# A graph layer on one core: more single-row reads on two queues, three loads per block, and the sums evicted by VectorE

## The edit

Groups read row by row rise from 9 to 13 on SyncE and from 10 to 14 on ScalarE, at evenly spaced places; their addresses are loaded 32 at a time instead of 16. A block's window sums come in three loads instead of nine, each over all 512 window rows, into slots of 150 columns a direction; the second weights are laid out to match. Placement and all steps behind it come two groups later. Two groups' sums go out in one store, with four eviction buffers instead of three, up to the last 16 groups. The radial attributes are loaded for four groups at once instead of two. The sums are evicted by VectorE, after the next group's first product, instead of by ScalarE.

```diff
-NROW = 9
-RB = 16
-NACT = 10
-RA = 16
+NROW = 13
+RB = 32
+NACT = 14
+RA = 32
+LATE = 2
+SLOT = 150
...
-            every = B[r0 * 8 * C:(r0 + 128 * NCH) * 8 * C].rearrange("(c p x) -> p c x", p=128, x=8 * C)
-            SP.dma_start(Z[:, j % 2, :, 0:C], every[:, :, 0:C]).then_inc(s_z[j % 2], 16)
-            for c in range(NCH):
...
-                SP.dma_start(z[:, C:C + 192].rearrange("p (k c) -> p k c", k=3), r[:, 1:4, C:C + 64]
-                             ).then_inc(s_z[j % 2], 16)
-                SP.dma_start(z[:, C + 192:448].rearrange("p (k c) -> p k c", k=3),
-                             d.rearrange("p (k c) -> p k c", k=3)[:, :, 0:32]).then_inc(s_z[j % 2], 16)
+            z = Z[:, j % 2, :, :].rearrange("p n (k c) -> p (n k) c", c=SLOT)
+            for to, of in pieces_of(z, r0 * 8 * C, 128 * NCH):
+                SP.dma_start(to, of).then_inc(s_z[j % 2], 16)
...
+        def pieces_of(z, o, n):
+            def rows(at, step, width):
+                return bass.AP(tensor=B.tensor, offset=o + at, ap=[[8 * C, n], [step, 3], [1, width]])
+            return ((z[:, :, 96:SLOT], rows(0, 53, SLOT - 96)), (z[:, :, 0:64], rows(3 * C, 2 * C, 64)),
+                    (z[:, :, 64:96], rows(3 * C + 64, 2 * C + 32, 32)))
...
-                for j in at(g, 2):
+                for j in at(g, 2 + LATE):
                     place(j, g)
...
             def store(g):
+                if g < NSP and g % 2 == 0:
+                    return
+                k = stores(g + 1) - 1
+                n = 2 if g < NSP else 1
+                h = g + 1 - n
                 SP.wait_ge(s_e, g + 1)
-                if g >= 2:
-                    SP.wait_ge(s_out[g % 2], 16 * (g // 2))
-                SP.dma_start(B[g * 128 * 2 * C:(g + 1) * 128 * 2 * C].rearrange("(p c) -> p c", c=2 * C), E[:, g % 3, :]
-                             ).then_inc(s_out[g % 2], 16)
+                if k >= 2:
+                    SP.wait_ge(s_out[k % 2], 16 * (k // 2))
+                SP.dma_start(B[h * 128 * 2 * C:(g + 1) * 128 * 2 * C].rearrange("(q p c) -> p q c", q=n, c=2 * C),
+                             E[:, h % 4:h % 4 + n, :]).then_inc(s_out[k % 2], 16)
...
-            def evac_sum(g):
-                AC.wait_ge(s_o, g + 1)
-                if g >= 3:
-                    AC.wait_ge(s_out[(g - 3) % 2], 16 * ((g - 3) // 2 + 1))
-                AC.activation(E[:, g % 3, :], bank[5 + g % 2][:, 0:2 * C], ACT.Copy).then_inc(s_e, 1)
...
+            def evac_sum(g):
+                V.wait_ge(s_o, g + 1)
+                if g >= 4:
+                    k = stores(g - 3) - 1
+                    V.wait_ge(s_out[k % 2], 16 * (k // 2 + 1))
+                V.tensor_copy(E[:, g % 4, :], bank[5 + g % 2][:, 0:2 * C]).then_inc(s_e, 1)
...
                     weigh(g, u)
-                for j in at(g, 6):
+                    if u == 0 and g:
+                        evac_sum(g - 1)
+                for j in at(g, 6 + LATE):
                     residual(j, True)
```

More of the change, by code:

```diff
@@ L51, in raws, with apart @@
     ready = due(n_nodes, n_edges)
-    free = [ready[j] + 6 for j in range(nt - 1) if ready[j + 1] - ready[j] >= 8 and ready[j] + 13 < ng]
+    free = [ready[j] + 6 + LATE for j in range(nt - 1) if ready[j + 1] - ready[j] >= 8 and ready[j] + 13 + LATE < ng]
     n = min(NRAW, len(free) // 3)
     return [(free[i * len(free) // n], free[i * len(free) // n] + 6) for i in range(n)]
+def apart(wanted, taken, ng):
+    out = []
+    for g in wanted:
+        near = sorted(range(max(g - 12, 12), min(g + 13, ng - 1)), key=lambda h: (abs(h - g), h))
+        out += [h for h in near if all(abs(h - k) >= 4 for k in list(taken) + out)][:1]
+    return out
 def single(n_nodes, n_edges):
@@ L60, in single @@
     raw = [g for k, g in raws(n_nodes, n_edges)]
-    n = min(NROW, len(raw))
-    some = [raw[(i + 1) * len(raw) // n - 1] + 15 for i in range(n)] if n else []
-    return [g for g in some if g < ng - 1]
+    return apart([(2 * i + 2) * (ng - 16) // (2 * NROW) for i in range(NROW)], raw, ng) if raw else []
 def single_act(n_nodes, n_edges):
@@ L69, in single_act, with side_by_side @@
     raw = [g for k, g in raws(n_nodes, n_edges)]
[L70 to L73, removed]
+    taken = raw + single(n_nodes, n_edges)
+    return apart([(2 * i + 2) * (ng - 16) // (2 * NACT + 1) for i in range(NACT)], taken, ng) if raw else []
+def side_by_side(n_nodes, n_edges):
+    nt, ng = plan(n_nodes, n_edges)
+    ready = due(n_nodes, n_edges)
+    return (ready[-1] >= ng and reach(n_nodes, n_edges)[-1] == G * ng and ng - 5 <= ready[-2] <= ng - 3
+            and ready[-3] + 5 + LATE <= ng - 3)
 def build(nc, a, n_nodes, n_edges):
@@ L92, in build @@
     EPS = 1e-5
-    ZW = 608
+    ZW = C + 3 * SLOT
     LAST = -(-n_edges // 128) - (NG - 1) * G
@@ L140, in build @@
         iota = sb("iota", [128, 128])
-        step8 = sb("step8", [128, 1])
+        step8 = sb("step8", [128, NCH + 1])
         bl = sb("bl", [128, 704])
-        w1s = sb("w1s", [48, 100])
+        w1s = sb("w1s", [112, 100])
         w2 = sb("w2", [100, 192])
@@ L171, in build @@
         bas = R[:, NG * G:2 * NG * G].bitcast(i32).rearrange("p (g t) -> p g t", t=G)
-        ea = sb("ea", [48, 3, GE])
+        ea = sb("ea", [112, 2, GE])
         e4 = sb("e4", [128, 2, EC, G, 4])
         hs = sb("hs", [100, 4, GE])
-        E = sb("E", [128, 3, 2 * C])
-        NZ = 2 * NCH * 448
+        E = sb("E", [128, 4, 2 * C])
+        ZP = 3 * SLOT
+        NZ = 2 * NCH * ZP
         ZD = sb("ZD", [128, NZ + 2 * NCH * 128])
@@ L495, in main_weights @@
             V.wait_ge(s_b, 48)
-            V.tensor_scalar(pos[:, :, :], pos[:, :, :].bitcast(i32), step8[:, 0:1], None, ALU.add).then_inc(s_pos, 1)
+            last = 1 if side_by_side(n_nodes, n_edges) else 0
+            for c in range(NCH):
+                m = V.tensor_scalar(pos[:, 0:NT - last, c], pos[:, 0:NT - last, c].bitcast(i32), step8[:, c:c + 1], None,
+                                    ALU.add)
+            if last:
+                m = V.tensor_scalar(pos[:, NT - 1, :], pos[:, NT - 1, :].bitcast(i32), step8[:, NCH:NCH + 1], None,
+                                    ALU.add)
+            m.then_inc(s_pos, 1)
         stats(0)
@@ L571, in build @@
         L = NT - 1
-        PAIR = ready[L] >= NG and ends[L] == G * NG and NG - 5 <= ready[L - 1] <= NG - 3 and ready[L - 2] + 5 <= NG - 3
-        lead = [max(ready[L - 2] + 4, -(-(ends[L] - SPAN + 16 * (c + 1)) // G)) for c in range(NCH)]
+        PAIR = side_by_side(n_nodes, n_edges)
+        NSP = max(NG - 16, 0) // 2 * 2
+        lead = [max(ready[L - 2] + 4 + LATE, -(-(ends[L] - SPAN + 16 * (c + 1)) // G)) for c in range(NCH)]
         def apart(j, placed):
@@ L587, in turned @@
             return zt[:, q, :]
+        def pieces_of(z, o, n):
[3 more added lines that the diff above has]
+                    (z[:, :, 64:96], rows(3 * C + 64, 2 * C + 32, 32)))
         def load_chunk(e, c, part):
             o = ((ends[L] - SPAN) * WIN + 128 * c) * 8 * C
[L591 to L600, removed]
+            z = Z[:, L % 2, c, :].rearrange("p (k c) -> p k c", c=SLOT)
+            to, of = pieces_of(z, o, 128)[part]
+            e.dma_start(to, of).then_inc(s_zc[c], 16)
         def place_chunk(c):
@@ L605, in place_chunk @@
                 PE.wait_ge(s_D, L + 1)
-            m = PE.matmul(bank[0][:, 0:448], D[:, L % 2, c, :], Z[:, L % 2, c, :], start=c == 0, stop=c == NCH - 1)
+            m = PE.matmul(bank[0][:, 0:ZP], D[:, L % 2, c, :], Z[:, L % 2, c, :], start=c == 0, stop=c == NCH - 1)
             if c == NCH - 1:
@@ L635, in load_nodes @@
                 SP.wait_ge(s_t5, j - 1)
-            SP.dma_start(z[:, 160:320], r[:, 0, :]).then_inc(s_z[j % 2], 16)
-            SP.dma_start(z[:, 320:512].rearrange("p (k c) -> p k c", k=3), r[:, 1:4, 0:64]).then_inc(s_z[j % 2], 16)
+            y = z[:, C:ZW].rearrange("p (k c) -> p k c", c=SLOT)
+            SP.dma_start(y[:, :, 96:SLOT], bass.AP(tensor=A.tensor, offset=j * 128 * 4 * C, ap=[[4 * C, 128], [53, 3], [1, 54]])
+                         ).then_inc(s_z[j % 2], 16)
+            SP.dma_start(y[:, :, 0:64], r[:, 1:4, 0:64]).then_inc(s_z[j % 2], 16)
             for k in range(3):
-                SP.dma_start(z[:, 512 + 32 * k:544 + 32 * k], r[:, 1 + k, 64 + 32 * k:96 + 32 * k]
-                             ).then_inc(s_z[j % 2], 16)
+                SP.dma_start(y[:, k, 64:96], r[:, 1 + k, 64 + 32 * k:96 + 32 * k]).then_inc(s_z[j % 2], 16)
         def places(j, i):
@@ L658, in place @@
                 PE.wait_ge(s_ro, 5 * n)
-            PE.wait_ge(s_z[j % 2], 16 * (2 * NCH + 1) * (j // 2 + 1))
+            PE.wait_ge(s_z[j % 2], 48 * (j // 2 + 1))
             PE.wait_ge(s_D, j + 1)
@@ L663, in place @@
             for c in range(NCH):
-                m = PE.matmul(bank[7][:, 0:448], D[:, j % 2, c, :], Z[:, j % 2, c, :], start=c == 0, stop=c == NCH - 1)
```

(131 more changed lines are left out.)

## What the kernel has to compute

```python
h = relu(layernorm(x))
x0, x1 = h[:, :64], h[:, 64:].reshape(N, 32, 3)
y0, y1 = (x0 @ W_l1_0 / 8)[src], (einsum('nud,uw->nwd', x1, W_l1_1) / sqrt(32))[src]
w = relu(edge_attr_10 @ W_fc1 / sqrt(10)) * sqrt(2) @ W_fc2 / 10   # radial net; w0..w3: 64, 64, 32, 32 columns
...
m0 = w0 * y0 * e0                     # e0, e1: the four edge attributes
m1 = (w1 * y0)[:, :, None] * e1[:, None, :]
m2 = (w2 * e0)[:, :, None] * y1
m3 = w3 * einsum('eud,ed->eu', y1, e1) / sqrt(3)
s0, s1, s2, s3 = (segment_sum(m, dst, N) / 4 for m in (m0, m1, m2, m3))
out = x + concat(x0 @ W_si0 + 0.5 * (s0 @ W_l2_00 + s3 @ W_l2_10) / sqrt(96),
                 einsum(x1, W_si1) + 0.5 * (s1 @ W_l2_01 + s2 @ W_l2_11) / sqrt(96))
```

## Baseline

| what | value |
|---|---|
| median of 3 runs | 3967.04 us |
| profiled execution, its own time | 3966.32 us |
| its span | 3962.3 us |
| TensorE (PE) busy | 3394.2 us, 86% |
| GpSimd (POOL) busy | 2976.5 us, 75% |
| VectorE (DVE) busy | 2054.9 us, 52% |
| ScalarE (ACT) busy | 1065.9 us, 27% |
| mean busy share of the DMA engines | 5 tenths in nearly every slice |
| granted TensorE clock, mean | 0.825 |

### Profiler output for the unedited kernel

The page is one execution under the profiler, slowest core; times in us unless marked ns, Lnnn a source line. Parts: engine busy times, 40 slices in busy tenths (PEclk is TensorE's granted clock), DMA queues, the critical chain, the costliest instruction groups (busy, mean ns, idle before and its releaser), DMA issues.

```text
span 3962.3 us, 77504 instructions
## 1 busy us (share of the span) xinstructions
PE 3394.2 (86%) x17464; PEld 1970.9 (50%) x17464; DVE 2054.9 (52%) x7426; ACT 1065.9 (27%) x2487; POOL 2976.5 (75%) x3151
## 2 busy tenths in 40 slices
PE   5788888888888989888889888888888888889988
PEld 4454444455444545444445554544455444545544
DVE  7454555455455545555455554555455455545554
ACT  5222222222222222222222222222222222222222
POOL 6777777777777777777777777777777777777776
PEclk8788888788778887888888888888788788878788
DMA  9555555555555555555555555555555555555554
GB/s 319 145 145 144 135 153 137 145 137 150 137 143 142 144 137 145 141 146 147 139 147 142 145 137 145 137 146 141 145 140 150 145 136 153 137 145 138 145 145 125
DMA packets 736220, 582.35 MB, mean 147 GB/s; under 512 B 399802, under 2 KB 659918, under 8 KB 735374
## 3 DMA queue, kind: packets, MB, share of 16 engines
q1 hardware_dynamic: 571872, 309.23, 27.3%
q0 software_dynamic: 151056, 258.05, 26.4%
q10 hardware_dynamic: 12830, 10.05, 0.9%
HBM read 421.90 MB, written 155.04 MB: 146 GB/s over the span
## 4 chain that ended last, share of the span: by engine, by line
POOL 46%; issue 17%; DMA 16%; PE 11%; DVE 8%; ACTq 1%; ACT 0%; SPq 0%; DVEq 0%; POOLq 0%
POOL R L845 45%; DMA R<-l_table,src 15%; DVE R L1086 4%; PE bank L664 4%; PE bank L1165 3%; DVE R L1083 3%; PE bank L1178 2%; PE bank L1155 2%; POOL ZD L280 1%; ACTq L1014 1%; DMA raw_rows<-ZD 0%; PE bank L707 0%; DMA x<-in_xp 0%; PE bank L687 0%; ACTq L1011 0%
## 5 line engine op out<-in xcount | busy, mean ns | idle before, releaser
L845 POOL DMA_INDIRECT R<-l_table,src x3063 | 2895.7, 945 | 934.1 <-issue 838.0
L1083 DVE TENSOR_TENSOR R<-bank,R 128x256 f32<-128x256 f32 x1574 | 664.9, 422 | 1774.5 <-DMA R<-l_table,src 1165.3
L1165 PE MATMUL bank<-w,hs 100*128 100x192 f32 x6446 | 1477.2, 376 | 84.1 <-DVE R L1086 79.2
L1165 PEld LDWEIGHTS bank<-w,hs 100*128 100x128 f32 x6446 | 1231.6, 220 | 470.2 <-issue 437.1
L1178 PE MATMUL bank<-R 128*32 128x320 f32 x6448 | 720.3, 523 | 382.0 <-DVE R L1086 375.5
L1086 DVE TENSOR_TENSOR R<-bank,R 128x192 f32<-128x192 f32 x3148 | 961.6, 347 | 0.0
L955 ACT ACTIVATE E<-bank 128x320 f32<-128x320 f32 x806 | 352.3, 437 | 2233.6 <-PE bank L1178 1394.4
L1155 PE MATMUL bank<-ea,w1s 10*100 10x512 f32 x1612 | 541.6, 753 | 10.1 <-DMA ea<-in_ea_p 9.3
L949 ACT ACTIVATE hs<-bank 100x512 f32<-100x512 f32 x806 | 435.7, 594 | 252.4 <-PE bank L1155 251.5
L1178 PEld LDWEIGHTS bank<-R 128*32 128x32 f32 x6448 | 147.7, 116 | 613.6 <-issue 611.8
L664 PE MATMUL bank<-ZD 128*128 128x448 f32 x776 | 421.7, 700 | 20.8 <-issue 20.8
(11 more groups left out here) (113 smaller groups left out, 855.1 us busy)
## 6 DMA issues: line engine op xcount, KB each, us to landing
s_tiles<-E SPq DMA_DIRECT2D x806, 160.0 KB
lone_act<-l_table ACTq DMA_DIRECT2D x5120, 0.6 KB
R<-l_table,src POOLq DMA_INDIRECT x3063
psc<-l_table SPq DMA_DIRECT2D x2560, 0.6 KB
ea<-in_ea_p SPq DMA_DIRECT2D x403, 96.0 KB
ZD<-s_tiles SPq DMA_DIRECT2D x392, 96.0 KB, 2.4
H<-l_table SPq DMA_DIRECT2D x2048, 0.6 KB
ZD<-s_tiles SPq DMA_DIRECT2D x97, 320.0 KB
```

Of the source, the lines that this page charges most:

```text
L845: PL.indirect_dma_start(out=Y[:, g % NB, t, :], out_offset=None, in_=T, in_offset=bass.IndirectOffsetOnAxis(ap=src[:, k:k + 1], axis=0),). ...
L1083: V.tensor_tensor(p[:, :, :, 0:64], w[:, :, 0:128].rearrange("p t (s c) -> p t s c", s=2), y[:, :, 0:64].unsqueeze(2).to_broadcast([128, n ...
L1165: m = PE.matmul(b[:, o * 192:(o + 1) * 192], hs[:, g % 4, t * 128:(t + 1) * 128], w2[:, :], start=True, stop=True, skip_group_check=True)
```

## On the chip

New time over old: 0.9927, so faster.

The changed kernel took 3940.02 us (median of four runs, 3935.55 to 3941.26) against 3967.69 us before: 27.7 us less, a ratio of 0.9927 with a 95% interval of 0.9912 to 0.9943. The forecast was 3927 us with a range of 3917 to 3948 us. So the direction and the range held, while 12 of the 40 us that the forecast counted on did not come. The profiled execution took 3939.58 us, its span was 3935.8 us.

A forecast was written before the change was run, and what follows sets the result against it. GpSimd's issue of gathers was taken to bound the kernel: 32 fewer at 1.250 us give 40.0 us, so 3967 - 40 = 3927 us, with the other changes fitting beside it; range 3917 to 3948 us.

The forecast's parts named there:

- The gathers bound the kernel at 1.250 us each, and 32 of them are worth 40.0 us.: GpSimd's gather issue, first gather to last: eight more row groups remove 32 gathers, and the end comes 40.0 us nearer.
- The eviction fits on VectorE.: VectorE: the sums' eviction, 437 ns on ScalarE, takes about 0.43 us for 320 columns and fits between pairs of gathers.
- The sum of 2.0 us out of 2.5: VectorE between two pairs of gathers, 2.5 us apart: 0.42 + 2 x 0.35, 0.43 and 0.48 for windows make 2.0 us.
- The extra rows on ScalarE and SyncE stand against fewer loads and stores.: ScalarE loses the eviction, gains about three row transfers a group; SyncE has fewer loads and stores, some two and a half more rows.
- The later placement only moves work by two groups.: Placement of blocks: coming later, it only moves work by two groups; no time was given to it.
- The strongest way to slower: SyncE falls behind, and the wait for stores holds VectorE, near 4025 us.: Eviction on VectorE: store waits, 3.7 us a block, net 1 us over 98 blocks, end near 4025 us; slower overall 0.07.

## Afterwards

### Why the prediction was right in direction and 13 us too low

The main cause of the gain: eight more groups of edges are read row by row, so GpSimd issues 32 gathers fewer, at 1.250 us each, 40.0 us in all. With the number of row groups alone put back to 9 and 10, the changed kernel took 3969.1 us, not measurably other than before. The main cause of the shortfall: the rows fill the issuing queues of SyncE and ScalarE, compute falls six buffers behind in places, and GpSimd waits 10.1 us for a buffer. With the single-row transfers replaced by four plain copies a group, that wait was gone and the kernel took 3929.8 us, while the load on the DMA engines, averaged over the span, stayed nearly the same.

That the measured time still fell into the range was in part luck. The prediction gave no worth to the later placement and to the fewer loads, so its sum gives 3927 us for the added row groups without them too; with the row groups alone added to the kernel before, the time was 4208.6 us.

Over the kernels with 3031 gathers the time follows GpSimd's wait for a buffer nearly one for one. The wait is the sum of its gaps that a product of VectorE ended, less 0.305 us each, the ordinary gap between two gathers:

| kernel | waiting, us | time, us |
|---|---|---|
| the change, four plain copies a group in place of the single rows | 0 | 3929.8 |
| the change | 10.1 | 3940.0 |
| the change, eviction back on ScalarE | 14.2 | 3945.6 |
| the change, block loads cut into nine | 38.0 | 3965.8 |
| the change, without the later placement | 232.7 | 4163.1 |
| the kernel before with the 13 and 14 row groups alone | 282.5 | 4208.6 |

Point by point:

- *The gathers bound the kernel at 1.250 us each, and 32 of them are worth 40.0 us.* Right. A gather is 945 ns and the ordinary gap 0.305 us before and after. This term was sized well, but the prediction let it pass whole to the end.
- *The eviction fits on VectorE.* Right. It took 486 ns instead of the 0.43 us that I scaled from a wider copy. The sum of 2.0 us out of 2.5 was too high: it counted the eviction and the windows for each pair of tiles, and they come once a group of two pairs (806 evictions against 1558 first products). With 9 and 10 groups of rows and the eviction on VectorE no gap of GpSimd exceeded 0.3 us, and with it back on ScalarE the changed kernel took 3945.6 us instead of 3940.0, so it was not the reason for the missing 12 us. The Trainium skill (DMA: Bandwidth & Descriptors, "SWDGE vs HWDGE vs iDMA") says that GpSimd writes the descriptors of its gathers into SBUF state that VectorE locks it out of during its 2-port perf mode. The trace shows no such cost here: with 806 copies more on VectorE a gather still takes 945 ns. Whether these copies, which read PSUM, use that mode no run shows.
- *The extra rows on ScalarE and SyncE stand against fewer loads and stores.* This is the step that failed: I counted transfers and gave them no time. (The count itself is 4 x 512 / 806 = 2.5 more rows a group on each of the two, not about three on ScalarE.) In the trace ten rows in a run take 3.19 us of ScalarE's queue, 0.32 us each, so 512 are about 163 us of issue for one group, and a load of 32 addresses stops a queue for 2.3 us more on ScalarE and 2.2 us on SyncE (medians). Fourteen groups on ScalarE are then about 2800 us of issue, thirteen on SyncE about 2580 us. On average that still fits, beside ScalarE's 748.3 us of activations, into the 3800 us between the first gather and the last, but ScalarE's timeline shows its activations standing in line behind its rows: the activation of the weights' first layer waited up to 9.6 us at a time and 893.4 us in total that the profile puts down to issue, and never so with four plain copies a group. A block's loads stood behind SyncE's rows. Of the shortfall 10.1 us of GpSimd's waiting are this term; the first gather came 1.4 us later and 1.6 us more lay between the last gather and the end, which no run separates from scatter. The Trainium skill (DMA: Bandwidth & Descriptors, "Issuing engines are not separate DMA queues") says that starting DMAs from several engines saves only the sequencer's time of starting them, "which is usually small relative to the DMA itself". Here the 0.32 us of starting are what such a row costs the kernel; how long the transfer of one row takes no view here shows.
- *The later placement only moves work by two groups.* Wrong. With the change kept and only that delay taken away the kernel took 4163.1 us, 223 us more: TensorE stood 474.4 us before placements, instead of 96.8 us. In the timeline of the longest wait the next group's weights stand behind the placement on TensorE, VectorE waits 11.19 us for them, and GpSimd 3.81 us for its buffer. The profile names no releaser for TensorE's wait before a placement; that it is the block's loads is supported by the run that cut three loads into nine, where that wait grew from 96.8 to 237.3 us and the time from 3940.0 to 3965.8 us.
- *The strongest way to slower: SyncE falls behind, and the wait for stores holds VectorE, near 4025 us.* The kind of event was right, and a part of it happened: VectorE waited 179.7 us for stores to free an eviction buffer. Most of that was covered by the six gather buffers. The size would have been passed without the rest of the change: the row groups alone, with nine loads and no delay, gave 4208.6 us.

What stays open: how the 10.1 us divide between ScalarE's late activations and SyncE's late loads. The timeline of the longest wait, 3.81 us, shows both, 1.90 us and 3.70 us of TensorE; in the second, 3.61 us, only ScalarE's late activation takes part. Neither queue was relieved alone. The paired stores with four buffers and the wider loads of radial attributes were not undone singly while the added rows stayed, so their share in making room on SyncE is not known.

### What to carry to other kernels

When work moves to a queue of transfers, price its issue by the transfer and ask what stands behind it in the same queue; here 0.32 us times 512 a group, ahead of an activation and of a block's loads. Putting a consumer off by two groups cost nothing that could be measured here (3969.1 us with all of the change but the added rows), and it kept TensorE from standing at late loads: the change was worth -28 us with that slack and +195 us without it (4163.1 - 3968.0). Where a producer runs ahead through a ring of buffers, sum its waits beyond the ordinary gap; that sum was the lost time here, to a few microseconds.

### What was not expected of the hardware

TensorE's granted clock around the longest wait, in the windows of the changed kernel (stretch and its length, busy time of PE, PEld, DVE, ACT, POOL, then the clock, DMA share, GB/s):

```profile
955.00:959.00 4.00, 2.93 (x20) 1.43 (x16) 2.50 (x10) 0.00 (x0) 2.96 (x4) 1.00 0.70 196
959.00:960.00 1.00, 0.17 (x1) 0.17 (x2) 0.97 (x4) 0.82 (x2) 0.82 (x1) 1.00 0.45 112
960.00:962.00 2.00, 2.00 (x12) 1.56 (x16) 0.82 (x4) 0.26 (x1) 1.57 (x2) 0.69 0.75 142
962.00:965.10 3.10, 3.09 (x12) 0.45 (x8) 2.64 (x9) 0.00 (x0) 2.22 (x3) 0.50 1.19 249
965.10:968.80 3.70, 0.01 (x1) 0.04 (x1) 0.00 (x0) 0.33 (x1) 2.84 (x3) 0.50 0.67 122
968.80:974.90 6.10, 6.10 (x10) 3.01 (x11) 0.00 (x0) 0.80 (x3) 3.78 (x4) 0.54 0.66 178
974.90:992.00 17.10, 14.38 (x99) 9.38 (x97) 12.98 (x53) 4.36 (x12) 8.55 (x10) 1.00 0.38 101
```

TensorE stood 1.90 us until 959.83 us. Its clock was at 1.00, the 2.4 GHz level, up to 960 us and fell in the two microseconds after, while TensorE was busy; from 962 us it was at 0.50, the 1.2 GHz level. So it was low before the wait of 3.70 us began, stayed low through it and through most of the placement behind it, and was at 1.00 again from 974.9 us on, after TensorE had worked through the 6.1 us before. The work in that stretch took longer than the same work at 1.00: eight products of the weights 2.07 us instead of 1.57, eight of the sums 1.30 instead of 0.74, four of the first layer 2.03 instead of 1.10, and the eight of the placement 6.04 us instead of 3.29 near the end of the kernel. That is 4.7 us, beside 5.6 us of the two waits themselves. Not every wait was followed by such a placement: at 405.62 us one took 3.26 us after TensorE had stood 1.61 us before it.
